# Attention 0's tail in a two-layer convolutional attention kernel: the output bias products in front of layer 1's first tokens, image 1's mean and variance among smaller pieces of them

## The chip, the cores and the metric

The kernel runs on all 8 cores of one Trainium2 chip, each core on two of the sixteen images, with no talk between cores. The metric is device microseconds of the slowest core, median of several runs.

## What is computed

Two attention blocks run one after the other, each with a residual. Each one first takes a group normalisation of its input (32 groups of 6 channels, over all 196 tokens of an image). Cut to what matters here:

```
x = x + L0(_gn(x))      # attention with low-rank additions, 12 heads of 16
x = x + L1(_gn(x))      # attention with a pooled (3x3) q, k and v

def _gn(v, G=32, eps=1e-05):
    g = v.reshape(B_, H_, W_, G, C_ // G)
    m = jnp.mean(g, axis=(1, 2, 4), keepdims=True)
    s = jnp.var(g, axis=(1, 2, 4), keepdims=True)
    return ((g - m) / jnp.sqrt(s + eps)).reshape(v.shape)

def L1(x):              # layer 1
    qkv = x @ w_qkv.T + b_qkv
    q = layer_norm(dwconv3x3(q, w_pool_q), g_q, b_q)    # k and v alike
    ...                 # softmax(q k + relative positions) v, plus q
    return o @ w_proj.T + b_proj
```

The bias b_v of v's layer norm passes through the softmax unchanged, so the kernel folds it into the output bias: a product of b_v with the projection's weights is added to b_proj once, before layer 1's output is made.

## The kernel before

Every engine has a program written out by hand, with semaphores between them. TensorE (PE) works strictly in its written order. The order of its attention part comes from one Python list, `attention_steps(layer)` (its body is below), which `attention(layer)` at L656 walks through, one product per entry.

The place of the change is the end of that list for layer 0, after the last heads' values. The entries there are:

- ("project", i, q): `project0` (L618), the output projection of image i with quad q of its heads. It completes the sum of input and attention in PSUM: image 0 in the two tiles bank_a, image 1 in bank_b 0. The matmuls are at L621.
- ("mean", i, 0) and ("var", i, 0): `group_norm_mean` (L480, matmul L486) and `group_norm_var` (L488, matmuls L498 and L500), tiny products of two columns that average image i's channel means and variances over groups, for layer 1's normalisation. They write bank_c.
- ("early", z, t): `tokens_qkv(t, 0, (z,))` (L684, matmuls L704): layer 1's q (t = 0) or k (t = 1) of image 0, half z of its tokens, into bank_b 1. The stationary operand is the normalised input xn_pad, the moving one the weights w_qkv.
- ("biases", 0, 0): `output_bias` (L744, matmuls L749): the three products of b_v with the projection's weights, 192 columns each onto 32 rows of bank_c. They need nothing of layer 0's result; they wait for attn_taken (bank_c is free) and for the weights' load.

After the list TensorE goes on with `tokens_qkv(0, 1)` and `tokens_qkv(1, 1)` (L790, L791: image 1's q and k, into bank_a), then the pooling products `convolve(0)` and `convolve(1)` (L725).

Beside this, for each image in turn, VectorE (DVE) takes statistics of the sum (L825), aggregates them (L837), subtracts the group mean and squares (L845, L846), and at last writes the normalised input xn_pad (L860, `group_norm_apply`). ScalarE (ACT) takes the sum to SBUF (L1110) and makes the inverse root of the variance with two activations (L1118, L1121). So an image's chain is: projection (PE), statistics (DVE), mean (PE), spread (DVE), variance (PE), inverse root (ACT), normalised input (DVE), tokens (PE). `tokens_qkv` waits for xn_ready, which L860 raises for each image. The list is one order for both chains: an image 1 product that stands behind an image 0 product waits for it, and the other way round.

ScalarE then copies the tokens of q and k to conv_in (`take_qkv`, L1143), in the order image 0 q, image 0 k, image 1 q, image 1 k. Image 0's copies wait for early_full, which is raised by the last product of the second half (z = 1) of each t. `convolve(0)` waits for both copies of image 0 and for image 1's q.

VectorE takes the bias products after image 1's normalised input (L1028), then scales w_o (L1030). No DMA is issued between L444 (the pooling weights) and L448, which is the first one of layer 1 (L398 issues all of these small moves into q_aug and k_aug).

The end of the list as it stands in the kernel before:

```
        steps += [("project", 0, 1), ("project", 0, 2), ("project", 1, 0), ("mean", 0, 0), ("project", 1, 1), ("var", 0, 0),
                  ("project", 1, 2), ("early", 0, 0), ("early", 1, 0), ("mean", 1, 0), ("early", 0, 1), ("var", 1, 0),
                  ("early", 1, 1), ("biases", 0, 0)]
```

Of the kernel before, what the change touches and what calls it, by code (L numbers as in the profile page):

```python
# [78 lines left out]
def attention_steps(layer):  # L79

    heads = G * NH
    steps = [("scores", 0, 0), ("scores", 0, 1), ("scoresT", 0, 0), ("scores", 0, 2)]
    for n in range(G * PAIRS):
        i, p = divmod(n, PAIRS)  # L90
        for m in range(2):
            steps += [("bias", i, 2 * p + m)]
            if 2 * n + 3 + m < heads:
                steps += [("scores", *divmod(2 * n + 3 + m, NH))]
        if n < G * PAIRS - 1:
            steps += [("scoresT", *divmod(n + 1, PAIRS))]
        else:
            steps += [("project", 0, 0), ("project", 0, 1)] if layer else [("sum", 0, 0), ("sum", 1, 0), ("project", 0, 0)]
        if n >= 2 and n % 2 == 0:
            steps += [("values", *divmod(n // 2 - 1, QUADS))]  # L100
    steps += [("values", 1, 2)]
    if layer == 0:
        steps += [("project", 0, 1), ("project", 0, 2), ("project", 1, 0), ("mean", 0, 0), ("project", 1, 1), ("var", 0, 0),
                  ("project", 1, 2), ("early", 0, 0), ("early", 1, 0), ("mean", 1, 0), ("early", 0, 1), ("var", 1, 0),
                  ("early", 1, 1), ("biases", 0, 0)]
    else:
        steps += [("project", 0, 2)] + [("project", 1, q) for q in range(QUADS)]
    return steps


def attention_uses_a(layer):
    uses = []
    for product, i, n in attention_steps(layer):
        if product == "scores":
            uses += [("scores", layer, i, n)]
        elif i == 0 and n == 0 and product == ("project" if layer else "sum"):
            uses += [("proj", layer, i, half) for half in range(2)]
    return uses
# [10 lines left out]
def attention_uses_b(layer):  # L129
    return [(product, layer, i, n) for product, i, n in attention_steps(layer) if product == "scoresT"  # L130
            ] + [("proj", layer, 1, z) for z in range(2) if layer]
# [22 lines left out]
def build(nc, a, out):  # L154
    with ExitStack() as ctx:
# [312 lines left out]
        def _(pe):  # L468
# [187 lines left out]
            def attention(layer):  # L656
                use = attention_uses_a(layer)[0]
                a_wait_free(pe, use)
                keep_warm(tile_a(use), WARM["aug", layer])
                pe.wait_ge(ident_ready, 1)  # L660
                pe.wait_ge(aug_loaded[0], 16 * MOVES * (layer + 1))
                for product, i, n in attention_steps(layer):
                    if product == "scores":
                        scores(layer, i, n)
                    elif product == "scoresT":
                        scores_t(layer, i, n)
                    elif product == "bias":
                        add_max(layer, i, n)
                    elif product == "values":
                        values(layer, i, n)  # L670
                    elif product == "project":
                        (project_attn if layer else project0)(i, n)
                    elif product == "sum":
                        add_input(i)
                    elif product == "biases":
                        output_bias()
                    elif product == "early":
                        tokens_qkv(n, 0, (i,))
                    elif product == "mean":
                        group_norm_mean(1, i, 1)  # L680
                    else:
                        group_norm_var(1, i, 1)
# [717 lines left out]
```

## Time and profile before

| what | value |
|---|---|
| median of 3 runs | 111.47 us (111.38 to 112.14) |
| the profiled execution's own time | 111.66 us |
| its span, first to last instruction, slowest core (core 4) | 109.5 us |
| spans of the 8 cores | 107.8 to 109.5 us |
| TensorE busy in the span | 100.8 us, 92% |
| VectorE, ScalarE, GpSimd busy | 71.5, 55.9, 23.5 us |

The profile is of one execution, and all times below are us from the start of core 4's span, unless another core is named. "PE" is TensorE's matmuls, "PEld" its weight loads, "SPq" SyncE's queue of DMA issues. One fp32 matmul of the program appears as two records, so "x8" at L704 is four matmuls. In the chain of waits, "issue" is time in which the engine waited for nothing that the profile can name, which includes waits whose signal it could not match. The ends of matmuls are modelled; their starts are the firmer numbers.

### The profile page before, as it was taken

What the parts mean: (1) busy time and instruction counts of PE and PEld (TensorE: products, weight loads), DVE (VectorE), ACT (ScalarE), POOL (GpSimd) and SP (SyncE); (2) the same over time, 40 slices, a digit from 0 to 9 for tenths busy, and PEclk for the clock granted to TensorE, in tenths of its full rate; (3) what the DMA queues carried; (4) which work ended last, traced back from release to release, by engine and by line L of the source; (5) the groups of instructions that cost most, each with busy time, mean ns of one, the idle gap of its engine ahead of it and who ended that gap; (6) DMA issues with size and microseconds to landing.
All of it is one profiled execution on the core that took longest, in us unless ns stands there. A gap on an engine that the chain in (4) does not pass through costs nothing.

```text
span 109.5 us, 2416 instructions; the slowest of 8 cores (107.8 to 109.5 us)
## 1 busy us (share of the span) xinstructions
PE 100.8 (92%) x936; PEld 85.3 (78%) x938; DVE 71.5 (65%) x193; ACT 55.9 (51%) x100; POOL 23.5 (21%) x34
## 2 busy tenths in 40 slices
PE   5998999969999999997999999999979979999980
PEld 2574499959898888776989997998969868888760
DVE  5878924678878998275250569088909685998480
ACT  7238485752675656223323066879634764657400
POOL 8990090000010222220000000305080720222200
PEclk9999999999999999999999999999999999999999
DMA  2797025658628988000000000053586510000003
GB/s 45 189 219 214 7 78 147 180 176 233 168 72 242 239 270 259 29 3 0 0 0 6 0 0 0 13 155 99 164 238 181 153 54 0 3 6 0 0 0 110
DMA packets 6950, 10.82 MB, mean 99 GB/s; under 512 B 843, under 2 KB 6109, under 8 KB 6940
## 3 DMA queue, kind: packets, MB, share of 16 engines
q1 hardware_dynamic: 6940, 10.68, 35.0%
q8 instruction: 7, 0.11, 0.5%
q14 instruction: 3, 0.02, 0.1%
HBM read 4.66 MB, written 0.30 MB: 45 GB/s over the span
## 4 chain that ended last, share of the span: by engine, by line
PE 61%; DVE 11%; ACT 7%; SPq 7%; issue 6%; DMA 4%; POOL 1%; DVEq 0%
PE bank_b L548 7%; SPq L398 7%; PE bank_c L569 7%; PE bank_b L537 6%; PE bank_b L512 5%; PE bank_b L475 4%; PE bank_a L526 4%; DMA q_aug<-rel 4%; PE bank_b L704 3%; PE bank_a L590 3%; PE bank_a L704 3%; PE bank_b L725 3%; ACT ln_sq L1154 2%; PE bank_c L526 2%; PE bank_a L580 2%
## 5 line engine op out<-in xcount | busy, mean ns | idle before, releaser
L1090 ACT ACTIVATE probs<-bank_b 98x784 f32<-98x784 f32 x24 | 19.8, 825 | 10.6 <-PE bank_b L548 10.6
L892 DVE TENSOR_REDUCE neg_max<-bank_a 98x2 fp32r<-98x392 f32 x32 | 16.9, 550 | 3.7 <-PE bank_a L526 3.6
L548 PE MATMUL bank_b<-ident_r,neg_max 98*98 98x196 f32 x96 | 17.5, 267 | 0.0
L1257 POOL TENSOR_TENSOR attn<-attn,sums 128x196 f32<-128x196 f32 x11 | 6.7, 606 | 41.2 <-DVE sums L910 41.2
L548 PEld LDWEIGHTS bank_b<-ident_r,neg_max 98*98 98x98 f32 x96 | 12.0, 164 | 3.5 <-issue 2.8
L537 PE MATMUL bank_b<-q_aug,k_aug 128*98 128x196 f32 x96 | 12.7, 255 | 0.0
L526 PE MATMUL bank_a<-k_aug,q_aug 128*98 128x196 f32 x64 | 11.0, 256 | 0.6 <-issue 0.6
L892 DVE TENSOR_REDUCE neg_max<-bank_c 98x2 fp32r<-98x392 f32 x16 | 8.8, 552 | 4.2 <-PE bank_c L526 4.1
L569 PE MATMUL bank_c<-probs,v_aug 128*32 128x196 f32 x192 | 10.5, 335 | 0.0
L537 PEld LDWEIGHTS bank_b<-q_aug,k_aug 128*98 128x98 f32 x96 | 10.5, 163 | 0.0
L512 PE MATMUL bank_b<-full,rel_w 128*84 128x56 f32 x112 | 10.0, 257 | 0.0
L512 PEld LDWEIGHTS bank_b<-full,rel_w 128*84 128x84 f32 x112 | 9.8, 162 | 0.0
L1082 ACT ACTIVATE attn<-bank_c 128x196 f32<-128x196 f32 x12 | 4.0, 334 | 9.7 <-PE bank_c L569 9.7
L526 PEld LDWEIGHTS bank_a<-k_aug,q_aug 128*98 128x98 f32 x64 | 8.2, 165 | 0.9 <-issue 0.8
L870 DVE TENSOR_TENSOR rel<-bank_b,rel 84x392 fp32r<-84x392 f32 x8 | 5.4, 694 | 5.2 <-ACT rel L1062 5.2
L903 DVE STREAM_TRANSPOSE sums_t<-attn 128x224 f32<-128x224 f32 x12 | 4.9, 406 | 4.7 <-issue 3.1
L1282 POOL TENSOR_TENSOR low<-full,high 96x392 fp32r<-96x392 f32 x2 | 2.4, 1198 | 24.7 <-ACT high L1159 24.7
L526 PE MATMUL bank_c<-k_aug,q_aug 128*98 128x196 f32 x32 | 5.7, 259 | 1.5 <-issue 0.8
L569 PEld LDWEIGHTS bank_c<-probs,v_aug 128*32 128x32 f32 x192 | 5.1, 109 | 2.4 <-issue 0.5
L1154 ACT ACTIVATE ln_sq<-ln_x 98x384 f32<-98x384 f32 x6 | 4.2, 743 | 4.8 <-DVE ln_x L955 4.8
L475 PE MATMUL bank_b<-idle 128*128 128x512 bf16 x15 | 5.4, 513 | 1.2 <-DVE idle L981 1.2
L1062 ACT ACTIVATE rel<-bank_b 84x392 fp32r<-84x392 f32 x8 | 5.1, 675 | 1.8 <-PE bank_b L512 1.8
(130 smaller groups left out, 181.0 us busy)
## 6 DMA issues: line engine op xcount, KB each, us to landing
conv_w<-in_conv_w SPq DMA_DIRECT2D x3, 771.8 KB
q_aug<-rel SPq DMA_DIRECT2D x16, 128.6 KB
q_aug<-high SPq DMA_DIRECT2D x8, 147.0 KB
k_aug<-high SPq DMA_DIRECT2D x8, 147.0 KB
q_aug<-low SPq DMA_DIRECT2D x4, 147.0 KB
k_aug<-low SPq DMA_DIRECT2D x4, 147.0 KB
w_qkv<-in_w_qkv SPq DMA_DIRECT2D x1, 432.0 KB
w_o_all<-in_w_o SPq DMA_DIRECT2D x1, 384.0 KB
```

The source lines that it names most:

```text
L398: sp.dma_start(tile[first:end:STRIDE, :, i].bitcast(F32).rearrange("r l c t -> r l (c t)"), src[:, i].rearrange("p c t -> p (c t)")).then_ ...
L475: mm(tile[:], idle[:, 0:128], idle[:, 0:tile.shape[-1]], start=True, stop=True)
L512: ins = mm(tile_b(use)[0:REL_ROWS, k, n * IC * W:(n + 1) * IC * W], rel_w[:, 2 * layer + axis, H - 1 - at:2 * H - 1 - at, :], src, start=T ...
L526: ins = mm(tile_a(use)[0:HALF, z * T:(z + 1) * T], q_aug[:, n // 2, i, n % 2, z * HALF:(z + 1) * HALF], k_aug[:, n // 2, i, n % 2, :], sta ...
L537: mm(tile_b(use)[0:HALF, m, z * T:(z + 1) * T], k_aug[:, p, i, m, z * HALF:(z + 1) * HALF], q_aug[:, p, i, m, :], start=(z == 0), stop=Fal ...
L548: ins = mm(dst[:, :, z * HALF:(z + 1) * HALF], neg_max[:, i, n, z:z + 1].to_broadcast([HALF, HALF]), ident_r[:].unsqueeze(1).to_broadcast( ...
L569: ins = mm(tile_c(quad)[32 * j:32 * j + 32], v_aug[:, z, i, 4 * q + j, :], probs[:, (2 * quad + j // 2) % PROBS, j % 2, z, :], start=(z == ...
L704: ins = mm(dst[0:HALO, z * C:(z + 1) * C], xn_pad[0:rows, i, k, z * HALF:z * HALF + HALO], w_qkv1[0:rows, k, t * C:(t + 1) * C], start=(k ...
L892: v.tensor_reduce(neg_max[:, i, 2 * p + m], tile_a(use)[0:HALF, 0:2 * T].rearrange("p (z t) -> p z t", z=2), AX_X, ALU.max, negate=True).t ...
L1090: s.activation(probs[0:HALF, pair % PROBS].rearrange("p m z t -> p m (z t)"), tile_b(use)[0:HALF, :, 0:2 * T], ACT.Exp).then_inc(b_done_of ...
L1154: s.activation(sq_by_head[t][:, :, rows].rearrange("p n r -> p r n") if t < 2 else sq_by_row[:, rows], ln_x[:, t, rows], ACT.Square, scale ...
L1257: v.tensor_tensor(attn[:, i, q, 0:T], attn[:, i, q, 0:T], sums[:, q, 0:T], ALU.mult).then_inc(attn_ready, 1)
```

## The change

Only the end of layer 0's list changes. The bias products move from its end to just behind the last projection. Image 1's mean moves from behind both halves of q to between them; its variance moves from between k's halves to in front of both. Nothing is added or removed.

```
     if layer == 0:
         steps += [("project", 0, 1), ("project", 0, 2), ("project", 1, 0), ("mean", 0, 0), ("project", 1, 1), ("var", 0, 0),
-                  ("project", 1, 2), ("early", 0, 0), ("early", 1, 0), ("mean", 1, 0), ("early", 0, 1), ("var", 1, 0),
-                  ("early", 1, 1), ("biases", 0, 0)]
+                  ("project", 1, 2), ("biases", 0, 0), ("early", 0, 0), ("mean", 1, 0), ("early", 1, 0), ("var", 1, 0),
+                  ("early", 0, 1), ("early", 1, 1)]
```

TensorE's order at this place before, from the last projection (L621) to image 1's tokens (L704 into bank_a); here one matmul of the program counts once:

```order
88 L621 MATMUL bank_b<-attn,w_o_all 96x196 x2
89 L704 MATMUL bank_b<-w_qkv,xn_pad 126x192 x4
90 L486 MATMUL bank_c<-mv,chan_consts 96x2
91 L704 MATMUL bank_b<-w_qkv,xn_pad 126x192 x2
92 L498 MATMUL bank_c<-mv,chan_consts 96x2
93 L500 MATMUL bank_c<-gd_sq,chan_consts 96x2
94 L704 MATMUL bank_b<-w_qkv,xn_pad 126x192 x2
95 L749 MATMUL bank_c<-w_o,head_consts 32x192 x3
96 L704 MATMUL bank_a<-w_qkv,xn_pad 126x192 x8
```

The same place in the changed kernel, L749 being the bias products, L486 image 1's mean, L498 and L500 its variance:

```order
88 L621 MATMUL bank_b<-attn,w_o_all 96x196 x2
89 L749 MATMUL bank_c<-w_o,head_consts 32x192 x3
90 L704 MATMUL bank_b<-w_qkv,xn_pad 126x192 x2
91 L486 MATMUL bank_c<-mv,chan_consts 96x2
92 L704 MATMUL bank_b<-w_qkv,xn_pad 126x192 x2
93 L498 MATMUL bank_c<-mv,chan_consts 96x2
94 L500 MATMUL bank_c<-gd_sq,chan_consts 96x2
95 L704 MATMUL bank_b<-w_qkv,xn_pad 126x192 x4
96 L704 MATMUL bank_a<-w_qkv,xn_pad 126x192 x8
```

The bias products went from the seventh group to the second, and two of the four halves of image 0's tokens, where one had stood, now follow image 1's variance. The orders of VectorE, ScalarE, GpSimd and SyncE are the same in both kernels.

## Rows read from the trace of the kernel before

**Rows 1.** The page: busy time by engine, and the chain's shares.
```profile
PE 100.8 (92%) x936; PEld 85.3 (78%) x938; DVE 71.5 (65%) x193; ACT 55.9 (51%) x100; POOL 23.5 (21%) x34
...
PE 61%; DVE 11%; ACT 7%; SPq 7%; issue 6%; DMA 4%; POOL 1%; DVEq 0%
```

**Rows 2.** The chain that ended last, 49.98 to 61.4: start, us, what.
```profile
49.98 0.74 PE bank_b L621 x4
50.73 0.65 issue
51.38 1.54 PE bank_b L704 x8
52.92 0.09 PE bank_c L486 x2
53.01 0.76 PE bank_b L704 x4
53.77 0.09 PE bank_c L498 x2
53.85 0.17 PE bank_c L500 x2
54.02 0.76 PE bank_b L704 x4
54.78 1.09 PE bank_c L749 x6
55.88 2.81 PE bank_a L704 x16
58.68 2.75 PE bank_b L725 x32
```

**Rows 3.** The timeline of VectorE: start, us, instruction, [idle before, releaser].
```profile
50.61 0.67 DVE L860 TENSOR_SCALAR xn_pad<-x_rows,gm,rstd 96x196 f32<-96x196 f32 x2 [1.11 <-issue]
...
51.96 0.15 DVE L837 BATCH_NORM_AGGREGATE mv<-stats 96x2 f32<-96x6 f32 x1
53.12 0.15 DVE L845 TENSOR_TENSOR gd<-mv,bank_c 96x2 f32<-96x2 f32 x1 [1.01 <-PE bank_c L486]
53.30 0.16 DVE L846 TENSOR_TENSOR gd_sq<-gd 96x2 f32<-96x2 f32 x1
...
54.65 0.67 DVE L860 TENSOR_SCALAR xn_pad<-x_rows,gm,rstd 96x196 f32<-96x196 f32 x2 [1.12 <-issue]
55.91 0.36 DVE L1028 TENSOR_TENSOR w_oq<-bank_c,w_oq 1x192 f32<-1x192 f32 x1 [0.59 <-PE bank_c L749]
```

**Rows 4.** The page: DMA's busy share in 40 slices of 2.74 us.
```profile
DMA  2797025658628988000000000053586510000003
```

**Rows 5.** The timeline of core 0, TensorE, its own time.
```profile
50.55 1.54 PE L704 MATMUL bank_b<-w_qkv,xn_pad 97*126 97x192 f32 x8 [0.65 <-issue]
```

**Rows 6.** The timeline of ScalarE at the same place.
```profile
54.06 0.26 ACT L1118 ACTIVATE rstd<-bank_c,eps_gn 96x2 f32<-96x2 f32 x1 [1.82 <-PE bank_c L500]
54.35 0.20 ACT L1121 ACTIVATE rstd<-rstd 96x2 f32<-96x2 f32 x1
54.46 0.85 ACT L1143 ACTIVATE conv_in<-bank_b 126x384 f32<-126x384 f32 x2
...
57.41 0.49 ACT L1143 ACTIVATE conv_in<-bank_a 126x384 f32<-126x384 f32 x1 [2.10 <-PE bank_a L704]
```

**Rows 7.** The timeline: weight loads of image 1's tokens.
```profile
55.80 2.58 PEld L704 LDWEIGHTS bank_a<-w_qkv,xn_pad 97*126 97x126 f32 x16 [0.30 <-issue]
```

**Rows 8.** The chain that ended last, its DMA part in layer 1.
```profile
77.66 0.21 SPq L398
...
85.67 3.99 DMA q_aug<-rel
```

**Rows 9.** Windows of core 0: busy by engine, then granted clock, DMA share, GB/s.
```profile
50.00:60.00 10.00, 9.46 (x72) 8.74 (x72) 3.16 (x14) 2.79 (x8) 0.00 (x0) 1.00 0.01 2
...
100.00:107.80 7.80, 4.65 (x38) 3.51 (x36) 3.15 (x12) 0.86 (x2) 0.61 (x1) 0.95 0.13 39
```

## The prediction

> **What bounds the kernel now.** I read the page first, then the chain of waits over the place of the change, then the timelines of the engines there, then the same place on other cores. The page has TensorE busy for 92% of the span, and 61% of the chain that ended last is on it [rows 1], so what TensorE waits for or does at this place is likely to be on the path. The chain says so for this very stretch: from 49.98 to 61.4 it runs through TensorE without a break, except for one piece, 0.65 us of "issue" at 50.73, between the last projection and layer 1's first tokens [rows 2]. The reader is to see what the timeline of VectorE puts beside it: image 0's normalised input (L860) runs from 50.61 to 51.28, and the tokens, which have it as their weights, start 0.10 later at 51.38 [rows 3]. So the 0.65 is the wait for image 0's input. It is no transfer: DMA stands at zero in the slices around 51 us [rows 4]. Core 0 has the same 0.65 before the same products [rows 5], and the other six cores have 0.65 or 0.66, so the slowest core is no special case.
>
> In this stretch TensorE also does the three bias products, 1.09 us at 54.78 [rows 2]. They depend on nothing that is made here. Their result is wanted by VectorE at 55.91 [rows 3], and by nothing else for some time.
>
> **The change part by part.** It removes and adds no instruction, only moves 3 of TensorE's; no DMA is issued or passed, and the other engines keep their order.
>
> The bias products move into the wait. They can start when the last projection ends, at 50.73: what they wait for was there long before, since the last attention tile had been taken before the projections that read it began, and the projections waited for the same weights. They last 1.09, to 51.82. Of this 0.65 falls where TensorE stood idle; the other 0.44 pushes image 0's first tokens from 51.38 to 51.82. At the other end 1.09 goes away between k's tokens and image 1's. Net, for TensorE alone: 1.09 - 0.44 = 0.65 us earlier at image 1's tokens, if nothing else there waits.
>
> Walking through with the pieces of [rows 2], where half of the 1.54 is 0.77 and the others are as they stand:
> - q, first half: 51.82 to 52.59.
> - image 1's mean, 0.09: 52.59 to 52.68. It needs the aggregates that end at 52.11 (51.96 + 0.15) [rows 3], so it has 0.48 in hand. It stood at 52.92: it is 0.33 earlier, although a bias block was put in front, because only one half of q stands ahead of it now.
> - q, second half, 0.76: to 53.44.
> - image 1's variance, 0.09 + 0.17: to 53.70. Its second product needs the squared spread, which ended 0.45 after the mean's end at 53.01 (53.46) [rows 3]; now about 53.13, before TensorE comes to it. No wait.
> - k, both halves, 1.52: to 55.22. Before, image 1's tokens began at 55.88; the difference is 0.66.
>
> Now the other chain that this meets, image 1's input. From the variance's end at 54.02 the inverse root takes until 54.55 [rows 6], the normalised input until 55.32 [rows 3]; with the 0.10 that image 0's tokens took after it, TensorE could begin at 55.42. That is 0.46 before it did, so today this chain is hidden, with 0.46 to spare. After the change its variance ends at 53.70, 0.32 earlier, so the input is there for TensorE at 55.10. TensorE arrives at 55.22. The two are within 0.12 of each other, and neither is much later than the other: moving the bias products alone would have put the variance's end at 54.47 (51.82 + 1.54 + 0.09 + 0.76 + 0.26) and image 1's tokens at 55.87, no earlier than before. So the edit to mean and variance is worth nothing by itself, but it is what lets the 0.65 through.
>
> Small bubbles. The weight loads of image 1's tokens start 0.30 after the last bias product's load [rows 7], where those within a block follow at once, so a passage between unlike products costs something. It is bounded by 0 and, for one passage, 0.30. Before, the passage into image 0's tokens was hidden in the 0.65; now it is not, but one in front of image 1's tokens (from the bias products) is replaced by one from k's tokens. The pieces count alike: two passages around the bias products before and after. I take 0 for the difference; if the newly exposed one came on top, the gain would be 0.35. In the other direction, if k to image 1's tokens passed without one, TensorE would arrive up to 0.2 earlier, but image 1's input at 55.10 would hold it: the gain ends at 0.78.
>
> The Trainium skill (TensorEngine Tiling, Key Properties) says that a change of the tiling mode drains TensorE. The bias products write 32 columns of the array, the tokens 126, and the 0.30 of [rows 7] may be such a drain. By that rule the number of changes is two before and two after; counted as both newly on the path it would be 0.60 and the gain 0.05, counted as moved it is 0.65, as above. The rule speaks for the first only if the changes of before were hidden, and the chain shows no gap there to hide them in.
>
> Costed at nothing, with their cover: image 0's tokens are complete later, q at 53.44 rather than 52.92 and k at 55.22 rather than 54.78. ScalarE takes them after image 1's inverse root, from 54.46 in one go [rows 6]. Now q's copy comes after 54.23, k's (0.48) at about 55.26 to 55.74. The next in ScalarE's queue is image 1's q, which before was released at 57.41, now some 0.65 earlier at 56.76, and the pooling products that need all three start at about 58.03. So ScalarE has 1.0 in hand before its next copy, and TensorE 2.3. VectorE takes the bias result as soon as it is through with image 1's input, and all it does next waits for the pooling products' end.
>
> What is late next: image 1's tokens, the pooling products (2.81 and 2.75), then the layer norm's chain. All of it is released by data and none by a transfer that ran on its own clock, as DMA had been idle since some 44 us [rows 4]. In layer 1 the chain passes through SyncE's issues from 77.66 and a last transfer of 3.99 us [rows 8], which are released by ScalarE's results too and move with them. So 0.65 should arrive at the end.
>
> **The sum.** The profiled execution: 111.66 - 0.65 = 111.01 us (span 108.9). It lay 0.19 above the median of the runs, so for the median 111.47 - 0.65 = 110.82 us, rounded to 110.8, or 0.6% less. A measurement of this kernel tells about 1% from no change, 1.1 us, so this is a real but small gain, inside that bound.
>
> **The rivals.**
> A. Image 1's chain ends last and gives less. For it: its margin falls from 0.46 to a tie, and any further delay of it goes straight to the path. Bubbles of up to 0.30 come in here as well. Against: each of its members has slack in front. With one passage of 0.30 the time is 111.1.
> B. The gain is given back later. For it: the last transfer of layer 1 takes 3.99 us in this execution [rows 8], and SyncE's queue is on the chain; if what ends there is decided by the speed of the transfers, the 0.65 shrinks. Against: the transfers start when ScalarE's and VectorE's results come. Time: 111.3 to 111.5.
> C. Slower: TensorE's clock. At the end of core 0's span, where TensorE is busy for only 4.65 of 7.80 us, the granted clock is 0.95 on average, that is, a part of it at the lower level of 1.2 GHz; at 50 to 60 us, busy for 9.46 of 10, it is 1.00 [rows 9]. If the new order let it fall once in front of image 1's tokens, the products from 55.22 on would take up to twice their 2.81 + 2.75 us: 5.56 - 0.65 = 4.9 more, 116.4 us. It decides from the point where the granted clock leaves 1.00 while the tokens run. Against it: the only idle time of TensorE in the stretch is removed, not lengthened.
> The Trainium skill (TensorE: Matmul & The Clock Gate, Part 1) says too that it is idleness that throttles the clock; the trace agrees, 0.95 in the emptier window against 1.00 in the full one.
> D. The change does not do what it says: the 0.65 is not image 0's input but something else that the bias products would wait for as well. Then nothing moves, 111.5. The 0.10 between L860's end and the tokens' start speaks against it.
>
> **How the numbers follow.** Forecast 0.80, A 0.09, B 0.05, C 0.02, D 0.04. The likeliest time is 110.8. The runs of before lie from 111.38 to 112.14, so a median of a few can be off by some 0.3 either way: with the bound of 0.78 this gives 110.3 at the low end. At the high end A lies inside, and with the same scatter most of B and D up to 111.5. Faster by over 1% needs 110.36 or less: 0.06, from the forecast's scatter alone. Slower by over 1%: C and a disturbed comparison, 0.03. Within 1%: 0.91.
>
> **What would show it.** In the changed kernel's profile the chain should have L749 right behind L621 with no "issue" of over 0.1 between, then the first tokens (four records, not eight), and no idle time of TensorE before L704 into bank_a over 0.1. Taking L621's end as zero, image 1's tokens should start 4.5 us after it (5.15 before), image 1's normalised input end 4.3 after it (4.59 before), and the first pooling product start at 7.3 (7.95 before). The stretch from there to the end should be as long as before within 0.3. I am wrong if an "issue" of 0.3 or more appears before either block of L704, if image 1's input ends over 0.2 after TensorE's arrival, if the stretch after the pooling products is longer by what was won, or if the granted clock falls below 1.00 between 50 and 70 us.

## The result

The changed kernel takes 111.03 us (median of 20 runs, 110.32 to 113.84) against 111.54 us for the kernel before (20 runs, 111.06 to 112.84). The ratio is 0.9947, with a 95% interval of 0.9925 to 0.9969: 0.6 us less, with 0.3 to 0.8 as its interval. It is taken over fast runs alone; the changed kernel's run of 113.84 fell into a slower state, in which one core had a lower clock. The prediction was 0.65 us less. The gain is inside the 1% within which the prediction had counted a time as unchanged.

The profile after is of core 1, whose span is 109.1 us; the projection ends at 51.11 there and at 50.73 in [rows 2], so times are compared from that end. The chain that ended last at the place of the change:

```profile
50.36 0.74 PE bank_b L621 x4
51.11 1.09 PE bank_c L749 x6
52.20 0.85 PE bank_b L704 x4
53.05 0.09 PE bank_c L486 x2
53.14 0.76 PE bank_b L704 x4
53.89 0.09 PE bank_c L498 x2
53.98 0.17 PE bank_c L500 x2
54.15 1.41 PE bank_b L704 x8
55.57 2.83 PE bank_a L704 x16
58.40 2.75 PE bank_b L725 x32
```

The 0.65 of "issue" in [rows 2] is gone: the bias products stand straight behind the projection. From its end to image 1's tokens it is 55.57 - 51.11 = 4.46 us, where it was 5.15 [rows 2]. One piece is longer than its like before, the first half of q behind the bias products: 0.85 for four records, where the others take 0.76.

The chain names TensorE throughout, but it cannot say which of two things that end together was waited for. The timelines can. VectorE, which answers to [rows 3], and the weight loads of image 1's tokens, which answer to [rows 7]:

```profile
52.34 0.15 DVE L837 BATCH_NORM_AGGREGATE mv<-stats 96x2 f32<-96x6 f32 x1
53.24 0.15 DVE L845 TENSOR_TENSOR gd<-mv,bank_c 96x2 f32<-96x2 f32 x1 [0.76 <-PE bank_c L486]
53.43 0.16 DVE L846 TENSOR_TENSOR gd_sq<-gd 96x2 f32<-96x2 f32 x1
...
54.78 0.67 DVE L860 TENSOR_SCALAR xn_pad<-x_rows,gm,rstd 96x196 f32<-96x196 f32 x2 [1.12 <-issue]
```

```profile
51.04 0.79 PEld L749 LDWEIGHTS bank_c<-w_o,head_consts 128*32 128x32 f32 x6 [0.26 <-issue]
52.13 0.62 PEld L704 LDWEIGHTS bank_b<-w_qkv,xn_pad 97*126 97x126 f32 x4 [0.30 <-issue]
...
55.52 1.11 PEld L704 LDWEIGHTS bank_a<-w_qkv,xn_pad 97*126 97x126 f32 x7 [0.25 <-issue]
```

Image 1's input ends at 55.45, and the weight load that needs it starts 0.07 later, after the load unit has stood idle for 0.25. In the kernel before, image 0's input ended at 51.28 and its tokens started 0.10 later [rows 2, rows 3]; here the input ends at 55.45 and the matmuls start at 55.55, again 0.10. So image 1's input seems to have become what ends last, though by little; run e3 below measures by how much.

ScalarE, which answers to [rows 6], was early enough for everything. It starts image 1's q at 57.12, 6.01 after the projection's end, for 57.41 - 50.73 = 6.68 before:

```profile
54.59 0.47 ACT L1143 ACTIVATE conv_in<-bank_b 126x384 f32<-126x384 f32 x1
55.60 0.49 ACT L1143 ACTIVATE conv_in<-bank_b 126x384 f32<-126x384 f32 x1 [0.55 <-PE bank_b L704]
57.12 0.49 ACT L1143 ACTIVATE conv_in<-bank_a 126x384 f32<-126x384 f32 x1 [1.03 <-PE bank_a L704]
```

All 8 cores say the same. In this table each number is a median over the cores, in us from the end of the last projection product (L621); "start" and "end" are those of the records in the traces. (The chain lets a piece begin where the one before it ends, so it has image 1's tokens of before at 5.15 and this table at 5.08.) For image 1's tokens the cores of one execution differ by 0.01 at most, so one execution is enough to read a hundredth of a microsecond here.

| kernel | first tokens start | image 1's variance ends | image 1's input ends | image 1's tokens start | pooling starts | last instruction |
|---|---|---|---|---|---|---|
| before | 0.65 | 3.30 | 4.59 | 5.08 | 7.79 | 57.91 |
| changed | 1.02 | 3.05 | 4.34 | 4.44 | 7.13 | 57.23 |
| e1, bias products alone | 1.02 | 3.70 | 4.99 | 5.09 | 7.78 | 57.90 |
| e2, mean and variance alone | 0.65 | 2.84 | 4.13 | 5.28 | 7.99 | 58.08 |
| e7, variance late | 1.02 | 3.70 | 4.99 | 5.09 | 7.78 | 57.84 |
| e6, mean late | 1.02 | 3.52 | 4.81 | 4.91 | 7.60 | 57.77 |
| e3, image 1's input not waited for | 1.02 | 3.05 | 4.34 | 4.30 | 6.91 | 57.17 |
| e9, other bank | 1.02 | 3.05 | 4.34 | 4.44 | 7.13 | 57.29 |
| e4, wide bias products | 0.81 | 2.84 | 4.14 | 4.24 | 6.92 | 57.01 |
| e8, wide ones, old order | 0.65 | 3.30 | 4.59 | 4.87 | 7.48 | 57.58 |

The changed kernel gains 0.64 at image 1's tokens, 0.66 at the pooling products and 0.68 at the end. From the first pooling product to the last instruction it takes 50.11 us, before 50.12. Nothing is given back.

### The profile page after: what moved, and what is told of

Read it like the earlier page. It is cut to its first block, busy times and chain, and to the rows that moved or that the text cites. A ratio compares the mean times of both kernels' runs of the same rounds, so it can differ in the third digit from the quotient of the medians.

```text
span 109.1 us, 2418 instructions; the slowest of 8 cores (107.2 to 109.1 us)
## 1 busy us (share of the span) xinstructions
PE 100.6 (92%) x938; PEld 84.7 (78%) x938; DVE 71.7 (66%) x193; ACT 56.1 (51%) x100; POOL 23.6 (22%) x34
## 4 chain that ended last, share of the span: by engine, by line
PE 56%; DVE 12%; DMA 8%; ACT 7%; SPq 7%; issue 6%; POOL 1%; DVEq 0%
PE bank_b L548 7%; SPq L398 7%; PE bank_c L569 7%; PE bank_b L537 6%; PE bank_b L512 5%; DMA chan_consts<-in_chan_consts 5%; PE bank_a L526 4%; DMA q_aug<-rel 4%; PE bank_b L704 3%; PE bank_a L590 3%; PE bank_a L704 3%; PE bank_b L725 3%; ACT ln_sq L1154 2%; PE bank_c L526 2%; PE bank_a L580 2%
```

## The experiments

### The bias products alone (e1)

```
-                  ("project", 1, 2), ("early", 0, 0), ("early", 1, 0), ("mean", 1, 0), ("early", 0, 1), ("var", 1, 0),
-                  ("early", 1, 1), ("biases", 0, 0)]
+                  ("project", 1, 2), ("biases", 0, 0), ("early", 0, 0), ("early", 1, 0), ("mean", 1, 0), ("early", 0, 1),
+                  ("var", 1, 0), ("early", 1, 1)]
```

> Only the bias products move to the front; image 1's mean and variance stay where they were among the tokens (mean behind both halves of q, variance between the halves of k). All times here from the end of the last projection product; image 1's tokens (L704 into bank_a) start at 5.08 before and at 4.44 after the whole change. Theory: image 1's input is released through the variance, which then stands as late as before; it ends at about 5.0 and image 1's tokens start at 5.1, so nothing is gained: ratio 1.000. Rival (the place of the bias products alone makes the gain): image 1's tokens start at 4.4 to 4.5, ratio 0.994.

The ratio to before is 1.0019 (0.9983 to 1.0054), and image 1's tokens start at 5.09. The rival falls. The chain of core 0 shows where the wait went; its projection ends at 50.67:

```profile
50.67 1.09 PE bank_c L749 x6
51.76 1.50 PE bank_b L704 x8
53.26 0.09 PE bank_c L486 x2
53.35 0.76 PE bank_b L704 x4
54.11 0.09 PE bank_c L498 x2
54.20 0.17 PE bank_c L500 x2
54.37 0.76 PE bank_b L704 x4
55.13 0.64 issue
55.76 2.85 PE bank_a L704 x16
```

The idle time is not in front of image 0's tokens any more but in front of image 1's, 0.64 us. It is another wait than the 0.65 of before, of the same size by chance: the input for image 1's tokens ends at 4.99, at a place where the bias products stood before and hid it.

### Mean and variance alone (e2)

```
+                  ("project", 1, 2), ("early", 0, 0), ("mean", 1, 0), ("early", 1, 0), ("var", 1, 0), ("early", 0, 1),
+                  ("early", 1, 1), ("biases", 0, 0)]
```

> Only image 1's mean and variance move forward; the bias products stay last. Theory: TensorE still waits 0.65 us for image 0's input and does its 1.09 us of bias products in front of image 1's tokens, so these start at 5.1, though image 1's input ends near 4.0 and not at 4.59: ratio 1.000. Rival (a part of the gain comes from the earlier mean and variance): image 1's tokens start at 4.7 or before, ratio 0.997 or less.

The ratio is 0.9997 (0.9971 to 1.0022), as expected. The start of image 1's tokens was missed: 5.28, which is 0.20 later than before and not the same. TensorE and VectorE of core 4, whose projection ends at 51.41:

```profile
52.06 0.89 PE L704 MATMUL bank_b<-w_qkv,xn_pad 97*126 97x192 f32 x4 [0.65 <-issue]
...
52.65 0.15 DVE L837 BATCH_NORM_AGGREGATE mv<-stats 96x2 f32<-96x6 f32 x1
52.91 0.24 PEld L486 LDWEIGHTS bank_c<-mv,chan_consts 96*96 96x96 f32 x2 [0.25 <-ACT x_rows L1110]
52.94 0.30 PE L486 MATMUL bank_c<-mv,chan_consts 96*96 96x2 f32 x2
```

Without the bias products in front, TensorE comes to the mean before VectorE has the aggregates. They end at 52.80, and the mean's weights, which are these aggregates, are loaded at 52.91, after 0.25 of idle load unit. (The row names ScalarE, whose copy ended at about the same time.) The mean starts 0.88 after the first tokens, in the changed kernel 0.76. By the starts of the records the even step would have put it at 0.73, so this wait takes 0.15 of the 0.20; the other 0.05 lies between the mean's own two records, 0.08 apart here and 0.03 before. So the bias products do a second service: they hold TensorE until the aggregates are there.

### The variance put back (e7), the mean put back (e6)

```
 e7
-                  ("project", 1, 2), ("biases", 0, 0), ("early", 0, 0), ("mean", 1, 0), ("early", 1, 0), ("var", 1, 0),
-                  ("early", 0, 1), ("early", 1, 1)]
+                  ("project", 1, 2), ("biases", 0, 0), ("early", 0, 0), ("mean", 1, 0), ("early", 1, 0), ("early", 0, 1),
+                  ("var", 1, 0), ("early", 1, 1)]
 e6
+                  ("project", 1, 2), ("biases", 0, 0), ("early", 0, 0), ("early", 1, 0), ("mean", 1, 0), ("var", 1, 0),
+                  ("early", 0, 1), ("early", 1, 1)]
```

> The changed kernel with only image 1's variance put back between the halves of k. Theory: image 1's input ends later by the half of k that now stands in front of the variance, 0.65 to 0.7: at 5.0 for 4.34, and image 1's tokens start at 5.1. Rival (TensorE's own arrival sets that start, and image 1's input has room): start at 4.5.

> The changed kernel with image 1's mean put behind both halves of q, directly in front of its variance. Theory: the variance has to wait for VectorE's spread (0.45 us from the mean's end), TensorE stands still for about 0.4 in front of the variance's second product, and image 1's tokens start at 4.85 to 4.9. Rival (the mean's place does not matter, the variance's alone does): start at 4.45.

The starts of image 1's tokens came out as the theory had them, within 0.01 us. With the variance behind one half of k, image 1's input ends at 4.99 and its tokens start at 5.09: the whole gain is gone, one run, 111.80 us. On core 3, whose projection ends at 51.19, the matmuls wait as in e1:

```profile
55.51 0.67 DVE L860 TENSOR_SCALAR xn_pad<-x_rows,gm,rstd 96x196 f32<-96x196 f32 x2 [1.77 <-issue]
...
56.28 1.38 PE L704 MATMUL bank_a<-w_qkv,xn_pad 97*126 97x192 f32 x7 [0.64 <-issue]
```

With the mean behind both halves of q (one run, 111.66 us), the tokens start at 4.91, and TensorE stands still inside the variance, since VectorE's spread cannot be hidden. Core 7:

```profile
54.19 0.31 PE L498 MATMUL bank_c<-mv,chan_consts 96*96 96x2 f32 x2
54.62 0.16 DVE L846 TENSOR_TENSOR gd_sq<-gd 96x2 f32<-96x2 f32 x1
...
54.84 0.33 PE L500 MATMUL bank_c<-gd_sq,chan_consts 96*96 96x2 f32 x2 [0.34 <-DVE gd_sq L846]
```

### When TensorE by itself would come (e3)

```
-                    pe.wait_ge(xn_ready, G + i + 1)
+                    pe.wait_ge(xn_ready, G + 1)
...
-                          xn_pad[0:rows, i, k, z * HALF:z * HALF + HALO],
+                          xn_pad[0:rows, i if t == 2 else 0, k, z * HALF:z * HALF + HALO],
```

> The changed kernel, but image 1's q and k tokens are made from image 0's normalised input and do not wait for image 1's; so layer 1's q and k of image 1 are left out. It shows when TensorE by itself would come to them. From the end of the last projection product, they start at 4.44 in the changed kernel. Theory: the two chains are tied, TensorE comes at 4.37 to 4.44 with a passage of 0.25 between k and these tokens, or at 4.30 without one. The prediction had it at 4.49, later than image 1's input. Rival: TensorE was ready well before, 4.2 or less, and image 1's input costs that much now.

They start at 4.30, the theory's value without a passage, and 0.14 before the changed kernel's 4.44. (The one run's whole time, 112.87 us, says nothing of this place: on cores 5 and 6 the last projection itself ends only at 52.4 and 52.6.)

Two things follow. First, image 1's input is what ends last in the changed kernel, and waiting for it costs more than the 0.14: the pooling products start at 7.13 there and at 6.91 here, 0.22 apart. The rest lies inside the tokens. TensorE on core 1 of the changed kernel, then on core 6 of e3:

```profile
54.02 1.55 PE L704 MATMUL bank_b<-w_qkv,xn_pad 97*126 97x192 f32 x8
55.55 2.85 PE L704 MATMUL bank_a<-w_qkv,xn_pad 97*126 97x192 f32 x16
```

```profile
55.49 1.55 PE L704 MATMUL bank_b<-w_qkv,xn_pad 97*126 97x192 f32 x8
56.88 2.77 PE L704 MATMUL bank_a<-w_qkv,xn_pad 97*126 97x192 f32 x16
```

Image 1's tokens last 0.08 longer where they had to wait: their first two records start 0.24 apart, in e3 0.165, the step of the others. The rows also show why the chain has no "issue" for this wait. In an unbroken stream a record starts 0.16 before the one in front of it ends (56.88 against 55.49 + 1.55 = 57.04); in the changed kernel only 0.02 of that overlap is left, but a gap it is not.

Second, there is no passage between k's tokens and image 1's; the weight loads of core 6 follow one another without idle time, where the changed kernel has 0.25:

```profile
55.47 1.28 PEld L704 LDWEIGHTS bank_b<-w_qkv,xn_pad 97*126 97x126 f32 x8
...
56.72 0.84 PEld L704 LDWEIGHTS bank_a<-w_qkv,xn_pad 97*126 97x126 f32 x5
```

So these blocks' waits, when they are met, cost nothing that shows here (three of the four waits of before are still there, and the fourth is met). The passages around the bias products must come from something else.

### Bias products in the shape of their neighbours (e9, e4, e8)

The tile goes to bank_a, since 128 rows of bank_c would meet reads of the mean and variance there; e9 is the control that changes the bank alone. The edit of e4 (e8 is the same in the old order):

```
-                    ins = mm(bank_c[CK:CK + BLK, 1, 0:C], bv1.to_broadcast([128, BLK]), w_o[1][:, q, :],
+                    ins = mm(tile_a(("qkv", 1, 1))[0:128, 0:C], bv1.to_broadcast([128, 128]), w_o[1][:, q, :],
...
+                    if t == 1:
+                        pe.wait_ge(biases_taken, 1)
```

> Control for the next one: the changed kernel with the bias products, still on 32 columns of weights, written to a tile of bank_a instead of bank_c, and image 1's k tokens, which use that tile next, wait for VectorE to have taken them. Theory and rival alike: no difference, first tokens at 1.02, image 1's at 4.44 from the end of the last projection product.

> As the control, but the bias vector is spread over 128 columns of weights instead of 32, so that the products have the shape of their neighbours. The passage into the bias products cost 0.12 and the one out of them 0.19 in the changed kernel, against the even step of 0.163 from product to product. Theory (the narrow products drain the array): both passages go, first tokens at 0.75 to 0.82 instead of 1.02, and image 1's at 4.2 to 4.3, as the mean then has to wait for VectorE's aggregates; ratio to before 0.992. Rival (the passages are the price of the waits in front of the blocks): first tokens at 1.02 and image 1's at 4.44; ratio 0.994.

> The kernel before, in its old order, with the bias products in 128 columns of weights into the tile of bank_a. Theory (the narrow products drain the array): the stretch from the second half of k to image 1's tokens is shorter by 0.3, so these start at 4.78 instead of 5.08; ratio 0.997. Rival (the waits are the price): 5.08, ratio 1.000.

The control changes nothing up to the pooling products (its one run, 111.65 us, is too little for a verdict on the time). With 128 columns the first tokens start at 0.81 instead of 1.02 and image 1's at 4.24 instead of 4.44. Core 5, whose projection ends at 50.23; the bias products are at L752 and the tokens at L706 here:

```profile
50.07 1.14 PE L752 MATMUL bank_a<-w_o,head_consts 128*128 128x192 f32 x6
51.04 0.82 PE L706 MATMUL bank_b<-w_qkv,xn_pad 97*126 97x192 f32 x4
```

```profile
49.90 1.01 PEld L752 LDWEIGHTS bank_a<-w_o,head_consts 128*128 128x128 f32 x6
50.88 0.68 PEld L706 LDWEIGHTS bank_b<-w_qkv,xn_pad 97*126 97x126 f32 x4
51.72 0.24 PEld L486 LDWEIGHTS bank_c<-mv,chan_consts 96*96 96x96 f32 x2 [0.16 <-issue]
```

The idle 0.26 and 0.30 of the load unit on either side of the narrow products are gone, and four times as many weight columns cost nothing, as their loads lie beside the matmuls. The 0.16 in front of the mean is new: TensorE now comes before the aggregates, as in e2. In the old order (e8) the pooling products start at 7.48 for 7.79: 0.31 less. Image 1's tokens start at 4.87, not at the expected 4.78, because 0.10 of the passage lies between the first and the second token record behind the narrow products and shows only after that start. The theory that the narrow shape costs the passages stands; that the waits do has fallen, as e4 and e8 keep all of them. The ratios are 0.9907 (0.9875 to 0.9938) for e4 and 0.9974 (0.9941 to 1.0007) for e8.

The Trainium skill (TensorEngine Tiling, Key Properties) says that a change of the tiling mode drains TensorE. These runs agree with it: 0.31 us for going to a block of 32 columns and coming back, by e8 against before. That the narrow shape is the cause is shown; that its way is a drain is not shown by any run here.

### The better version beside the changed kernel (f1, f2)

> The changed kernel once more, as the control for the next one on the same chip. Ratio to before 0.994; image 1's tokens start at 4.44 from the end of the last projection product, first pooling product at 7.13.

> The changed kernel with the bias vector on 128 columns of weights and the tile in bank_a, the same code as e4_wide_biases. Theory (the narrow products drain the array, and 0.21 us of that is on the path): first pooling product at 6.92, 0.21 before that of the control, time 0.2 us less: ratio to before 0.992. Rival (what e4 gained over the changed kernel was scatter between executions): ratio as the control's.

The traces repeat themselves: pooling products at 7.13 and 6.92, last instruction at 57.27 and 57.01 (medians over the cores). The times do not follow: the wide version was expected at a ratio to before of 0.992 and came out at 0.9948 (0.9901 to 0.9994), beside 0.9957 (0.9915 to 0.9999) for the changed kernel, and the two medians, 111.38 and 111.18 us, even stand the other way round. These runs are too scattered to tell the two apart. So by the traces the wide version is 0.2 us ahead at the pooling products on every core, in both of its executions, while a gain in the whole time over the changed kernel is not shown.

## Why the prediction was right, and which step was not

- **The 0.65 is the wait for image 0's input, and the bias products can fill it.** Right. They start where the projection ends, and the idle time is gone.
- **The bias products alone would bring nothing.** Right: predicted 55.87 for 55.88 of before, measured 5.09 for 5.08 (e1).
- **"Worth nothing by itself" for mean and variance.** The time is the same within the interval, but by the trace it is worth 0.2 us less than nothing (e2). The prediction saw that the mean needs the aggregates, and worked this out with the bias products in front, where it had 0.48 in hand; it did not do so without them.
- **TensorE's arrival at 55.22 against image 1's input at 55.10.** This is the step that failed. They were called a near tie with TensorE later. Measured by the starts of records, TensorE by itself comes at 4.30 (e3) and with the input at 4.44, so TensorE is the earlier by 0.14. The working compared two kinds of time: 55.22 goes back to 55.88, the end of the bias products in the chain, and 55.10 to the start of a token record. The tokens' first record starts with its weight load at 55.80 [rows 7], 0.08 before 55.88. So image 1's input had 0.38 to spare before and not 0.46. In the terms of the table TensorE's forecast arrival is 55.22 - 0.08 - 50.73 = 4.41, too late by another 0.11.
- **0.65 as the worth of the wait.** This term was too small for TensorE by itself: e3 starts the pooling products at 6.91, the kernel before at 7.79, which is 0.88. The traces show the parts. In front of the wait stood 0.65 of idle time; a product that need not wait starts 0.16 before the end of the projection (e4); and the second record behind a wait comes 0.07 late. Together 0.88.
- **The input as a bound.** The prediction had the case that came about as its far bound: TensorE earlier, held by image 1's input, a gain of 0.78. The bound contains the 0.08 of the mixed times, and the input came 0.07 later than predicted (4.34 for 4.27), as the first half of q behind the bias products takes 0.85 and not 0.77. That leaves 0.63; image 1's tokens gained 0.64.
- **The passages counted alike, 0 for the difference.** The count was right, two before and two after. What they come from was open between the waits and the narrow shape, and e9, e4 and e8 settled that it is the shape.
- **The sum.** Two terms are missing in it, and they all but cancel: TensorE alone gained 0.88 at the pooling products and not 0.65, and the wait for image 1's input takes 0.22 back. What remains is 0.66 there and 0.68 at the end, for 0.65 forecast. That the idle time would be filled and the gain come through is the prediction's merit; that the number fits this closely is luck.
- **Rival A**, image 1's chain ending last, is what happened. It costs 0.22 us, against the 0.3 that it was given, and does not show in the sum only because of the term above. **B** is out: 50.11 us after the first pooling product for 50.12. **C** is out: the granted clock is 1.00 from 50 to 60 us, as in this window of core 0, which answers to [rows 9], with TensorE now busy throughout. The 0.95 of [rows 9] lies behind TensorE's last product: between 105 and 107.8 us of that core it is busy for 0.00, and the clock is 0.85. **D** is out: the bias products waited for nothing.

```profile
50.00:60.00 10.00, 10.00 (x78) 9.09 (x76) 3.39 (x14) 2.90 (x8) 0.00 (x0) 1.00 0.01 2
```

## What to carry to other kernels

Work without dependencies pays in front of a wait, but moving it there gains only what the next chain lets through: trace both chains to the point where they meet, in the same kind of time, and move the small products that feed the second one forward too (at the pooling products 0.01 by one edit, -0.20 by the other, 0.66 by both). Before a filler is placed, ask what else it was hiding where it stood, and what it holds back where it goes. And a few products of another shape in a dense stream cost more than their own time: here giving them their neighbours' shape, with three quarters of their result unused, was worth 0.2 to 0.3 us in the traces.

## What the runs showed of the hardware that was not expected

- A wait of TensorE costs more than the idle time that the profile shows for it: 0.65 of idle time in front of image 0's tokens was worth 0.88 us (e3 against before), and a wait with no visible gap, in front of image 1's tokens, 0.22 us (e3 against the changed kernel).
- Three products of 32 weight columns between products of 96 to 126 columns cost 0.31 us beyond their own steps; in 128 columns they cost nothing extra, and their weight loads, 1.01 us for 0.79, are hidden.
- A part of the scatter of the whole time lies far behind the change. In both main profiles one core takes 50.9 to 51.0 us after the first pooling product, where the others take 50.0 to 50.3; it is core 4 before and core 1 after. In the changed kernel's core 1, TensorE stands idle in the middle of layer 1's attention for the last transfer of image 1's relative positions:

```profile
84.41 3.01 SPq L398 DMA_DIRECT2D q_aug<-rel  x2
...
89.50 0.39 PE L526 MATMUL bank_c<-k_aug,q_aug 128*98 128x196 f32 x2 [0.63 <-DMA q_aug<-rel]
```

  Core 4 of the kernel before stands idle for 0.71 at the same place. These two cores are 0.8 and 0.9 us behind the median of their eight, which is more than the change is worth, and the metric takes the slowest core. The profiles of e2, e8 and f2 have no such core. Why the transfer is late on one core was not tried. Another part of the scatter lies ahead of the change: the last projection ends at 49.9 to 50.9 us on the cores of before, and at 50.0 to 51.2 in the changed kernel.
